# A GRU recurrence on one core: the twelve gate pieces of a step, shared out anew among its three accumulator banks

## The chip, the cores and the metric

One core of one Trainium2 chip runs the kernel. Times are device microseconds (us), the median of several runs; details come from one execution taken by the hardware profiler. TensorE is called PE, VectorE DVE, ScalarE ACT, GpSimd POOL and SyncE SP, as in the rows of the profile.

## The reference

The input x is 4 x 512 x 512. First an attention layer with conditioned normalisation is added to it, then a GRU that runs over the 512 tokens one after the other, with a hidden state of 4 x 512. Cut to the part that matters here:

```python
def cell(h, x):
    gi = x @ W_ih + b_ih
    gh = h @ W_hh + b_hh
    i_r, i_z, i_n = jnp.split(gi, 3, axis=-1)
    h_r, h_z, h_n = jnp.split(gh, 3, axis=-1)
    r = sigmoid(i_r + h_r)
    z = sigmoid(i_z + h_z)
    n = tanh(i_n + r * h_n)
    h_new = (1.0 - z) * n + z * h
    return (h_new, h_new)
...
x = x + attention(x, cond)
x = x + scan(cell, initial_state=cond, inputs=x)
```

r is the reset gate, z the update gate, n the candidate. Everything is in 32-bit floats.

## The kernel before

The attention part runs for about the first quarter of the time; the change touches nothing in it. After it come 512 **steps** of the recurrence, T = 512, one per token. The hidden state has four chunks of 128 elements; chunks 0 and 1 are **half A**, chunks 2 and 3 **half B**. The state lies transposed, the element number on the partitions and (chunk, batch) along the columns, so that it can be the stationary operand of the matmul of the next step.

**PE in a step.** `hidden_side` (L606 to L617) multiplies one half of the old state (two chunks k) by 128 columns of W_hh for one accumulator bank: for each k four matmuls of 128 columns, one in each column group of 32 (j). A 32-bit matmul leaves two records in the trace, so one call is 8 matmuls and 16 records, and a step has six calls, 96 records. The three banks of a step are `r_bank` (reset gate, all four chunks), `zna_bank` (update and candidate of half A) and `znb_bank` (update and candidate of half B). The order is: wait for half A of the state (semaphore `h_a`), then its share of r and of zna; wait for half B (`h_b`), then its share of r (`r_sum`), of zna (`zna_sum`), and both shares of znb (`znb_sum`). Behind this stands filler work for other times: a piece of the input side of a later block of 32 tokens (`gi_piece`, L448, 354 of the 512 steps) or of the rows to be sent out (`rows_of_block`, L639, 60 steps).

**DVE in a step**, in the order of its queue: transpose of r_bank into `rT` (L1003); transpose of zna_bank into `znT` (L987); the scan that forms the tanh arguments of half A from r and h_n (`candidate(0)`, L992), which writes them to a bank; the scan that forms the new state of half A (`new_state(0)`, L998, releases `h_a`); then the same three for half B: transpose of znb_bank (L987), `candidate(1)` (L992), `new_state(1)` (L998, releases `h_b`). The transposes work on 32 x 32 blocks.

**ACT in a step**: sigmoid of r, all 16 columns (L791, waits for rT); for half A sigmoid of z (L797, waits for its transpose) and tanh (L800, waits for candidate(0)); the same for half B; then `seed` (L770 and L771), which writes the input sides of the step after the next into its three banks.

The banks of even and odd steps differ (0 to 2, 3 to 5). Every engine works through its own queue in program order and waits on semaphores; there is no scheduler. In some steps DVE has an evacuation of 384 columns (L875) or an addition to the output (L979) behind `new_state(1)`, and SP issues transfers of seeds and rows.

## Time and profile before

| what | value |
| --- | --- |
| median of 3 runs | 2168.26 us (2167.17 to 2169.71) |
| the profiled execution, its own time | 2165.0 us |
| its span | 2163.1 us |
| PE busy in the span | 2109.4 us, 98% |
| DVE busy | 1243.8 us, 58% |
| ACT busy | 1120.8 us, 52% |
| granted TensorE clock, mean | 0.999 of full speed |

The span runs from the first to the last instruction of the profile; what lies outside of it is the difference of 1.9 us to the execution's own time. Matmuls are pipelined, and each of the records in the recurrence lasts 273 ns while four of them run side by side in the column groups; so the busy time of PE says that something was always in flight, not that PE could take no more. The chain of waits and the timeline of one step tell more than the shares do.

### The profile page before, as it was taken

What the parts mean: (1) busy time and instruction counts of PE and PEld (TensorE: products, weight loads), DVE (VectorE), ACT (ScalarE), POOL (GpSimd) and SP (SyncE); (2) the same over time, 40 slices, a digit from 0 to 9 for tenths busy, and PEclk for the clock granted to TensorE, in tenths of its full rate; (3) what the DMA queues carried; (4) which work ended last, traced back from release to release, by engine and by line L of the source; (5) the groups of instructions that cost most, each with busy time, mean ns of one, the idle gap of its engine ahead of it and who ended that gap; (6) DMA issues with size and microseconds to landing.
All of it is one profiled execution on the core that took longest, in us unless ns stands there. A gap on an engine that the chain in (4) does not pass through costs nothing.

```text
span 2163.1 us, 129945 instructions
## 1 busy us (share of the span) xinstructions
PE 2109.4 (98%) x58481; PEld 1696.9 (78%) x58481; DVE 1243.8 (58%) x4459; ACT 1120.8 (52%) x4603; POOL 188.5 (9%) x227
## 2 busy tenths in 40 slices
PE   8999999999999999999999999999999999999997
PEld 5665666656888888888888888888888888888776
DVE  4775756666455555555555555555555555555554
ACT  4775766655444444444444444444444444444544
POOL 4443333331000000000000000000000000000000
PEclk9999999999999999999999999999999999999999
DMA  6000000004200001000000101000000000010000
GB/s 223 1 21 2 2 21 1 2 1 137 93 26 23 27 18 29 17 26 20 27 21 23 29 18 28 17 27 18 28 17 26 20 27 23 20 31 17 24 5 13
DMA packets 47224, 62.00 MB, mean 29 GB/s; under 512 B 8240, under 2 KB 40524, under 8 KB 46668
## 3 DMA queue, kind: packets, MB, share of 16 engines
q1 hardware_dynamic: 45652, 50.38, 7.4%
q8 instruction: 460, 7.54, 1.5%
q0 software_dynamic: 528, 3.15, 0.4%
q14 instruction: 96, 0.79, 0.1%
q10 hardware_dynamic: 488, 0.15, 0.0%
HBM read 29.80 MB, written 16.78 MB: 22 GB/s over the span
## 4 chain that ended last, share of the span: by engine, by line
PE 90%; DVE 4%; ACT 3%; issue 1%; POOL 1%; DMA 0%; SPq 0%; DVEq 0%; POOLq 0%; ACTq 0%
PE ps L614 60%; PE ps L448 8%; PE ps L372 7%; PE ps L517 7%; PE ps L538 3%; PE ps L554 3%; DVE znT L987 2%; PE ps L434 2%; DVE xb L998 1%; ACT z_trip L797 1%; ACT xb L800 1%; PE ps L439 1%; PE ps L639 0%; DMA x1T<-in_L_cond_W_emb 0%; POOL qk_rs L345 0%
## 5 line engine op out<-in xcount | busy, mean ns | idle before, releaser
L614 PE MATMUL ps<-wqkv,xb 128*4 128x128 f32 x49152 | 1465.8, 273 | 30.7 <-DVE xb L998 25.0
L614 PEld LDWEIGHTS ps<-wqkv,xb 128*4 128x4 f32 x49152 | 1225.2, 87 | 248.1 <-DVE xb L998 144.1
L797 ACT ACTIVATE z_trip<-znT 128x8 f32<-128x8 f32 x1024 | 218.6, 213 | 367.5 <-DVE znT L987 367.5
L998 DVE TENSOR_TENSOR_SCAN xb<-z_trip,xb 128x24 f32<-128x24 f32 x1024 | 212.9, 208 | 260.2 <-ACT xb L800 260.2
L1003 DVE STREAM_TRANSPOSE rT<-ps 128x128 f32<-128x128 f32 x512 | 162.2, 317 | 342.2 <-PE ps L614 342.1
L987 DVE STREAM_TRANSPOSE znT<-ps 128x128 f32<-128x128 f32 x1024 | 312.7, 305 | 66.1 <-PE ps L614 5.1
L791 ACT ACTIVATE r_pair<-rT 128x16 f32<-128x16 f32 x512 | 111.7, 218 | 437.1 <-DVE rT L1003 437.1
L448 PE MATMUL ps<-wih,x1T 128*32 128x256 f32 (+1 forms) x4096 | 243.2, 326 | 1.3 <-issue 1.3
L755 ACT ACTIVATE probs<-ps,negmax 128x512 f32<-128x512 f32 x256 | 173.4, 690 | 105.6 <-DVE negmax L926 105.5
L992 DVE TENSOR_TENSOR_SCAN ps<-r_pair,znT 128x16 f32<-128x16 f32 x1024 | 204.1, 199 | 35.8 <-DVE znT L987 1.1
L517 PE MATMUL ps<-wqkv,xnT 128*128 128x384 f32 x512 | 204.4, 487 | 1.0 <-ACT xnT L701 1.0
L800 ACT ACTIVATE xb<-ps 128x16 f32<-128x16 f32 x1024 | 190.6, 186 | 21.7 <-DVE ps L992 1.0
L771 ACT ACTIVATE ps<-seeds 128x256 f32<-128x256 f32 x512 | 194.5, 380 | 0.0
L372 PEld LDWEIGHTS ps<-ident,probs 128*128 128x128 f32 x1024 | 121.9, 141 | 63.5 <-issue 25.7
L926 DVE TENSOR_REDUCE negmax<-ps 128x1 f32<-128x512 f32 x256 | 158.8, 682 | 14.9 <-PE ps L538 14.0
L770 ACT ACTIVATE ps<-seeds 128x128 f32<-128x128 f32 x512 | 141.1, 276 | 12.1 <-PE ps L625 12.1
L372 PE MATMUL ps<-ident,probs 128*128 128x128 f32 x1024 | 144.0, 274 | 2.4 <-ACT probs L755 2.2
L448 PEld LDWEIGHTS ps<-wih,x1T 128*32 128x32 f32 x4096 | 127.1, 110 | 7.8 <-issue 4.6
L345 POOL TENSOR_TENSOR qk_rs<-qk_ms,half_neg 128x8 f32<-128x8 f32 x64 | 106.7, 1668 | 11.7 <-POOL qk_ms L343 11.7
L934 DVE COPY probsT<-ps 128x512 f32<-128x512 f32 x128 | 87.8, 690 | 24.6 <-PE ps L372 24.3
L760 ACT ACTIVATE probsT<-ps 128x512 f32<-128x512 f32 x128 | 75.9, 597 | 44.8 <-PE ps L372 43.6
L554 PEld LDWEIGHTS ps<-probsT,v_sb 128*32 128x32 f32 x2048 | 52.0, 109 | 44.1 <-issue 41.1
(79 smaller groups left out, 931.3 us busy)
## 6 DMA issues: line engine op xcount, KB each, us to landing
gi_spill<-gi_image SPq DMA_DIRECT2D x64, 192.0 KB, 2.3
seeds<-gi_spill SPq DMA_DIRECT2D x226, 32.0 KB
seeds<-gi_spill SPq DMA_DIRECT2D x282, 16.0 KB
seeds<-blank SPq DMA_DIRECT2D x10, 384.0 KB, 3.3
out<-xb SPq DMA_DIRECT2D x60, 64.0 KB
wih<-in_L_cond_W_ih SPq DMA_DIRECT2D x1, 3072.0 KB, 15.2
xb<-in_x SPq DMA_DIRECT2D x3, 1024.0 KB, 5.5
seeds<-blank SPq DMA_DIRECT2D x1, 3072.0 KB, 20.8
```

The source lines that it names most:

```text
L372: return nc.tensor.transpose(dst, src, ident[:])
L448: last = nc.tensor.matmul(ps[QD * j:QD * j + QD, bank, first:first + width], x1T[:, k, b, BLK * block_no:BLK * block_no + BLK], gate_cols( ...
L517: return nc.tensor.matmul(ps[:, pj(n), 0:3 * P], xnT[:, b % 2, k, P * t:P * t + P], wqkv[:, k, :].rearrange("p (a g n) -> p a g n", a=3, g ...
L614: last = nc.tensor.matmul(ps[QD * j:QD * j + B, bank, 0:P], hist_flat[:, first:first + 3 * B - 2:3], weights, start=False, stop=False, ski ...
L755: nc.scalar.activation(probs[:, hh, :], ps[:, SC[hh], :], ACT.Exp, bias=negmax[:, m % 2, hh:hh + 1], accum_out=sums[:, m % 2, hh:hh + 1]). ...
L771: nc.scalar.activation(ps[:, zna_bank:znb_bank + 1, 0:P].rearrange("p h (g n) -> p h g n", g=2), seeds[:, step % RING, P:3 * P].rearrange( ...
L797: nc.scalar.activation(z_trip[:, 8 * half:8 * half + 8, 2], znT[:, half, 0:16:2], ACT.Sigmoid).then_inc(s[z_name], 1)
L800: nc.scalar.activation(elements(step, half).rearrange("p (e s) -> p e s", s=3)[:, :, 0:3:2], arguments(step, half)[:, 1:16:2].unsqueeze(2) ...
L987: return nc.vector.transpose(znT[:, half, :].rearrange("p (r k b s) -> p k r s b", r=4, k=4, b=B, s=2), ps[:, bank, 0:P])
L992: return nc.vector.tensor_tensor_scan(arguments(step, half), r_pair[:].rearrange("p e s -> p (e s)")[:, first:first + 16], znT[:, half, 16 ...
L998: return nc.vector.tensor_tensor_scan(next_elements(step, half), z_trip[:].rearrange("p e s -> p (e s)")[:, 24 * half:24 * half + 24], ele ...
L1003: nc.vector.transpose(rT[:], ps[:, r_bank, 0:P]).then_inc(s["rT_ready"], 1)
```

## The change

The twelve pieces of a step (three gates by four chunks, 32 columns wide for each j) stay the same, and each bank still takes four of them. They are dealt out in another way. Bank one is now `rza_bank`: reset and update of half A. Bank two is `rbna_bank`: reset of half B in its first 64 columns, candidate of half A in its last 64. Bank three, `znb_bank`, is as before. The order in which PE fills the banks is kept, as are the waits on `h_a` and `h_b`.

DVE turns rza_bank into `rzT` (128 columns), then the 64 columns of half A's candidate into `nT`, forms candidate(0), and only then turns the 64 columns of half B's reset gate into `rT`, ahead of new_state(0). It so has eight instructions in a step where there were seven. ACT takes the sigmoid of r in two pieces of 8 columns: that of half A, followed at once by the sigmoid of z of half A, both out of `rzT`; that of half B stands behind the tanh of half A and waits for `rT`. The seeds are still written by two instructions, one of 128 columns and one of 256, with the banks and pieces matched to the new dealing. The tanh arguments of half A go to bank one, those of half B to bank three.

```diff
@@ -119,8 +119,10 @@
-        rT = sb("rT", [P, P])
-        znT = sb("znT", [P, 2, P])
+        rzT = sb("rzT", [P, P])
+        nT = sb("nT", [P, P // 2])
+        rT = sb("rT", [P, P // 2])
+        znT = sb("znT", [P, P])
         r_pair = sb("r_pair", [P, 16, 2])
         z_trip = sb("z_trip", [P, 16, 3])
...
         def arguments(step, half):
-            return ps[:, step_banks(step)[1 + half], 2 * P:2 * P + 16]
+            return ps[:, step_banks(step)[2 * half], 2 * P:2 * P + 16]
...
-            def hidden_side(bank, gates, chunks, step, half):
+            def gate_pair(k, unit):
+                if unit == RB_NA:
+                    return whh[:, k, :].rearrange("p (u q) -> p u q", u=2)[:, :, 2 * P:4 * P].rearrange("p u (c j x) -> p u c j x", j=4, x=QD)
+                gates, chunks = (slice(0, 2), slice(0, 2)) if unit == RZ_A else (slice(1, 3), slice(2, 4))
+                return whh[:, k, :].rearrange("p (g c j x) -> p g c j x", c=KT, j=4, x=QD)[:, gates, chunks, :, :]
+
+            def hidden_side(bank, unit, step, half):
                 for k in (2 * half, 2 * half + 1):
                     first = step % HIST * ENTRY + 3 * (1 + B * k) + 1
                     for j in range(4):
-                        weights = whh[:, k, :].rearrange("p (g c j x) -> p g c j x", c=KT, j=4, x=QD)[:, gates, chunks, j, :]
+                        weights = gate_pair(k, unit)[:, :, :, j, :]
...
-            R_GATE, ZN_GATES = 0, slice(1, 3)
-            ALL_CHUNKS, CHUNKS_A, CHUNKS_B = slice(0, 4), slice(0, 2), slice(2, 4)
+            RZ_A, RB_NA, ZN_B = range(3)
...
-                r_bank, zna_bank, znb_bank = step_banks(step)
+                rza_bank, rbna_bank, znb_bank = step_banks(step)
                 pe.wait_ge(s["h_a"], step + 1)
                 pe.wait_ge(s["seeded"], step + 1)
-                hidden_side(r_bank, R_GATE, ALL_CHUNKS, step, 0)
-                hidden_side(zna_bank, ZN_GATES, CHUNKS_A, step, 0)
+                hidden_side(rza_bank, RZ_A, step, 0)
+                hidden_side(rbna_bank, RB_NA, step, 0)
                 pe.wait_ge(s["h_b"], step + 1)
-                hidden_side(r_bank, R_GATE, ALL_CHUNKS, step, 1).then_inc(s["r_sum"], 1)
-                hidden_side(zna_bank, ZN_GATES, CHUNKS_A, step, 1).then_inc(s["zna_sum"], 1)
-                hidden_side(znb_bank, ZN_GATES, CHUNKS_B, step, 0)
-                hidden_side(znb_bank, ZN_GATES, CHUNKS_B, step, 1).then_inc(s["znb_sum"], 1)
+                hidden_side(rza_bank, RZ_A, step, 1).then_inc(s["rza_sum"], 1)
+                hidden_side(rbna_bank, RB_NA, step, 1).then_inc(s["rbna_sum"], 1)
+                hidden_side(znb_bank, ZN_B, step, 0)
+                hidden_side(znb_bank, ZN_B, step, 1).then_inc(s["znb_sum"], 1)
...
             def seed(step):
-                r_bank, zna_bank, znb_bank = step_banks(step)
-                nc.scalar.activation(ps[:, r_bank, 0:P], seeds[:, step % RING, 0:P], ACT.Copy)
-                nc.scalar.activation(ps[:, zna_bank:znb_bank + 1, 0:P].rearrange("p h (g n) -> p h g n", g=2),
-                                     seeds[:, step % RING, P:3 * P].rearrange("p (g h n) -> p h g n", g=2, h=2),
-                                     ACT.Copy).then_inc(s["seeded"], 1)
+                rza_bank, rbna_bank, znb_bank = step_banks(step)
+                sixths = seeds[:, step % RING, :].rearrange("p (h s n) -> p h s n", h=2, s=3)
+                nc.scalar.activation(ps[:, rbna_bank, 0:P].rearrange("p (h n) -> p h n", h=2), sixths[:, :, 1, :], ACT.Copy)
+                nc.scalar.activation(ps[:, rza_bank:znb_bank + 1:2, 0:P].rearrange("p h (s n) -> p h s n", s=2),
+                                     sixths[:, :, 0:3:2, :], ACT.Copy).then_inc(s["seeded"], 1)
...
-                act.wait_ge(s["rT_ready"], step + 1)
-                nc.scalar.activation(r_pair[:, :, 1].rearrange("p (c b) -> p c b", b=B), rT[:].rearrange("p (c r) -> p c r", r=QD)[:, :, 0:B],
-                                     ACT.Sigmoid).then_inc(s["r_ready_gru"], 1)
-                for half, names in ((0, ("znaT_ready", "za_done", "va_done", "na_done")),
-                                    (1, ("znbT_ready", "zb_done", "vb_done", "nb_done"))):
-                    transposed, z_name, v_name, n_name = names
-                    act.wait_ge(s[transposed], step + 1)
-                    nc.scalar.activation(z_trip[:, 8 * half:8 * half + 8, 2], znT[:, half, 0:16:2],
-                                         ACT.Sigmoid).then_inc(s[z_name], 1)
-                    act.wait_ge(s[v_name], step + 1)
-                    nc.scalar.activation(elements(step, half).rearrange("p (e s) -> p e s", s=3)[:, :, 0:3:2],
-                                         arguments(step, half)[:, 1:16:2].unsqueeze(2).broadcast_to([P, 8, 2]),
-                                         ACT.Tanh).then_inc(s[n_name], 1)
+                def tanh(half):
+                    return nc.scalar.activation(elements(step, half).rearrange("p (e s) -> p e s", s=3)[:, :, 0:3:2],
+                                                arguments(step, half)[:, 1:16:2].unsqueeze(2).broadcast_to([P, 8, 2]),
+                                                ACT.Tanh)
+
+                act.wait_ge(s["rzaT_ready"], step + 1)
+                nc.scalar.activation(r_pair[:, 0:8, 1], rzT[:, 0:16:2], ACT.Sigmoid).then_inc(s["ra_done"], 1)
+                nc.scalar.activation(z_trip[:, 0:8, 2], rzT[:, 16:32:2], ACT.Sigmoid).then_inc(s["za_done"], 1)
+                act.wait_ge(s["va_done"], step + 1)
+                tanh(0).then_inc(s["na_done"], 1)
+                act.wait_ge(s["rbT_ready"], step + 1)
+                nc.scalar.activation(r_pair[:, 8:16, 1], rT[:, 0:16:2], ACT.Sigmoid).then_inc(s["rb_done"], 1)
+                act.wait_ge(s["znbT_ready"], step + 1)
+                nc.scalar.activation(z_trip[:, 8:16, 2], znT[:, 0:16:2], ACT.Sigmoid).then_inc(s["zb_done"], 1)
+                act.wait_ge(s["vb_done"], step + 1)
+                tanh(1).then_inc(s["nb_done"], 1)
...
-                def transpose_zn(half, bank):
+                rza_bank, rbna_bank, znb_bank = step_banks(step)
+
+                def transpose_sums(into, bank, first, blocks):
                     return nc.vector.transpose(
-                        znT[:, half, :].rearrange("p (r k b s) -> p k r s b", r=4, k=4, b=B, s=2), ps[:, bank, 0:P])
-
-                def candidate(half):
+                        into[:].rearrange("p (r k b s) -> p k r s b", r=4, k=blocks, b=B, s=2), ps[:, bank, first:first + QD * blocks])
+
+                def candidate(half, sums):
                     first = 16 * half
                     return nc.vector.tensor_tensor_scan(
                         arguments(step, half),
                         r_pair[:].rearrange("p e s -> p (e s)")[:, first:first + 16],
-                        znT[:, half, 16:32], 0.0, ALU.mult, ALU.add)
+                        sums, 0.0, ALU.mult, ALU.add)
 
...
-                dve.wait_ge(s["r_sum"], step + 1)
-                nc.vector.transpose(rT[:], ps[:, r_bank, 0:P]).then_inc(s["rT_ready"], 1)
-
-                dve.wait_ge(s["zna_sum"], step + 1)
-                transpose_zn(0, zna_bank).then_inc(s["znaT_ready"], 1)
-                dve.wait_ge(s["znaT_ready"], step + 1)
-                dve.wait_ge(s["r_ready_gru"], step + 1)
-                candidate(0).then_inc(s["va_done"], 1)
+                dve.wait_ge(s["rza_sum"], step + 1)
+                transpose_sums(rzT, rza_bank, 0, 4).then_inc(s["rzaT_ready"], 1)
+
+                dve.wait_ge(s["rbna_sum"], step + 1)
+                transpose_sums(nT, rbna_bank, P // 2, 2).then_inc(s["naT_ready"], 1)
+                dve.wait_ge(s["naT_ready"], step + 1)
+                dve.wait_ge(s["ra_done"], step + 1)
+                candidate(0, nT[:, 0:16]).then_inc(s["va_done"], 1)
+                transpose_sums(rT, rbna_bank, 0, 2).then_inc(s["rbT_ready"], 1)
                 dve.wait_ge(s["na_done"], step + 1)
                 dve.wait_ge(s["za_done"], step + 1)
                 new_state(0).then_inc(s["h_a"], 1)
 
                 dve.wait_ge(s["znb_sum"], step + 1)
-                transpose_zn(1, znb_bank).then_inc(s["znbT_ready"], 1)
+                transpose_sums(znT, znb_bank, 0, 4).then_inc(s["znbT_ready"], 1)
                 dve.wait_ge(s["znbT_ready"], step + 1)
-                candidate(1).then_inc(s["vb_done"], 1)
+                dve.wait_ge(s["rb_done"], step + 1)
+                candidate(1, znT[:, 16:32]).then_inc(s["vb_done"], 1)
                 dve.wait_ge(s["nb_done"], step + 1)
                 dve.wait_ge(s["zb_done"], step + 1)
                 new_state(1).then_inc(s["h_b"], 1)
```

On DVE, one step of the recurrence; znT, rT, rzT and nT are the transposed sums, ps the accumulator banks, xb the state's history. Before:

```order
L1003 STREAM_TRANSPOSE rT<-ps 128x128 [waits r_sum]
L987 STREAM_TRANSPOSE znT<-ps 128x4x4x2x4 [waits zna_sum]
L992 SCALAR_TENSOR_TENSOR ps<-r_pair,znT 128x16 [waits r_ready_gru,znaT_ready]
L998 SCALAR_TENSOR_TENSOR xb<-z_trip,xb 128x24 [waits za_done,na_done]
L987 STREAM_TRANSPOSE znT<-ps 128x4x4x2x4 [waits znb_sum]
L992 SCALAR_TENSOR_TENSOR ps<-r_pair,znT 128x16 [waits znbT_ready]
L998 SCALAR_TENSOR_TENSOR xb<-z_trip,xb 128x24 [waits zb_done,nb_done]
```

The same step of DVE now:

```order
L997 STREAM_TRANSPOSE rzT<-ps 128x4x4x2x4 [waits rza_sum]
L997 STREAM_TRANSPOSE nT<-ps 128x2x4x2x4 [waits rbna_sum]
L1002 SCALAR_TENSOR_TENSOR ps<-r_pair,nT 128x16 [waits ra_done,naT_ready]
L997 STREAM_TRANSPOSE rT<-ps 128x2x4x2x4
L1008 SCALAR_TENSOR_TENSOR xb<-z_trip,xb 128x24 [waits za_done,na_done]
L997 STREAM_TRANSPOSE znT<-ps 128x4x4x2x4 [waits znb_sum]
L1002 SCALAR_TENSOR_TENSOR ps<-r_pair,znT 128x16 [waits rb_done,znbT_ready]
L1008 SCALAR_TENSOR_TENSOR xb<-z_trip,xb 128x24 [waits zb_done,nb_done]
```

The second transpose is half as wide, and the other half of its bank is turned between the first candidate and the first new state; the second candidate has one more wait. On ACT, one step with the seeds at its end; r_pair and z_trip hold the gates. Before:

```order
L791 ACTIVATE r_pair<-rT 128x16 [waits rT_ready]
L797 ACTIVATE z_trip<-znT 128x8 [waits znaT_ready]
L800 ACTIVATE xb<-ps 128x8x2 [waits va_done]
L797 ACTIVATE z_trip<-znT 128x8 [waits znbT_ready]
L800 ACTIVATE xb<-ps 128x8x2 [waits vb_done]
L770 ACTIVATE ps<-seeds 128x128
L771 ACTIVATE ps<-seeds 128x2x128
```

The same step of ACT now:

```order
L803 ACTIVATE r_pair<-rzT 128x8 [waits rzaT_ready]
L804 ACTIVATE z_trip<-rzT 128x8
L798 ACTIVATE xb<-ps 128x8x2 [waits va_done]
L808 ACTIVATE r_pair<-rT 128x8 [waits rbT_ready]
L810 ACTIVATE z_trip<-znT 128x8 [waits znbT_ready]
L798 ACTIVATE xb<-ps 128x8x2 [waits vb_done]
L778 ACTIVATE ps<-seeds 128x128
L779 ACTIVATE ps<-seeds 128x2x128
```

The sigmoid of z of half A moved ahead of the candidate's transpose, and the sigmoid of half B's reset gate is an instruction of its own between the two halves.

## Rows read from the trace of the kernel before

**Rows 1.** The page: span, and the shares of the chain that ended last

```profile
span 2163.1 us, 129945 instructions
...
PE 90%; DVE 4%; ACT 3%; issue 1%; POOL 1%; DMA 0%; SPq 0%; DVEq 0%; POOLq 0%; ACTq 0%
```

**Rows 2.** Timeline (start us, us, engine, line, operation, tiles, shapes, count [idle before, releaser]), one step

```profile
1530.28 0.21 DVE L998 TENSOR_TENSOR_SCAN xb<-z_trip,xb 128x24 f32<-128x24 f32 x1 [0.25 <-ACT xb L800]
...
1531.23 0.32 DVE L1003 STREAM_TRANSPOSE rT<-ps 128x128 f32<-128x128 f32 x1 [0.74 <-PE ps L614]
...
1531.58 0.22 ACT L791 ACTIVATE r_pair<-rT 128x16 f32<-128x16 f32 x1 [0.67 <-DVE rT L1003]
1531.67 0.32 DVE L987 STREAM_TRANSPOSE znT<-ps 128x128 f32<-128x128 f32 x1
1532.02 0.21 ACT L797 ACTIVATE z_trip<-znT 128x8 f32<-128x8 f32 x1 [0.22 <-DVE znT L987]
1532.02 0.20 DVE L992 TENSOR_TENSOR_SCAN ps<-r_pair,znT 128x16 f32<-128x16 f32 x1
...
1532.26 0.19 ACT L800 ACTIVATE xb<-ps 128x16 f32<-128x16 f32 x1
1532.29 0.62 PE L448 MATMUL ps<-wih,x1T 128*32 128x128 f32 x16
1532.47 0.21 DVE L998 TENSOR_TENSOR_SCAN xb<-z_trip,xb 128x24 f32<-128x24 f32 x1 [0.25 <-ACT xb L800]
1532.60 0.29 DVE L987 STREAM_TRANSPOSE znT<-ps 128x128 f32<-128x128 f32 x1
...
1532.92 0.20 DVE L992 TENSOR_TENSOR_SCAN ps<-r_pair,znT 128x16 f32<-128x16 f32 x1
...
1533.37 0.21 DVE L998 TENSOR_TENSOR_SCAN xb<-z_trip,xb 128x24 f32<-128x24 f32 x1 [0.25 <-ACT xb L800]
...
1534.33 0.32 DVE L1003 STREAM_TRANSPOSE rT<-ps 128x128 f32<-128x128 f32 x1 [0.75 <-PE ps L614]
```

**Rows 3.** The same timeline, PE and its weight loads in the same step

```profile
1529.64 2.54 PEld L614 LDWEIGHTS ps<-wqkv,xb 128*4 128x4 f32 x96 [0.54 <-DVE xb L998]
1529.64 2.83 PE L614 MATMUL ps<-wqkv,xb 128*4 128x128 f32 x96
...
1532.74 2.83 PE L614 MATMUL ps<-wqkv,xb 128*4 128x128 f32 x96
```

**Rows 4.** Busy time of L614 by slices of 0.1 us (slice, PE busy, weight loads busy)

```profile
1530.30:1530.40 0.10, 0.10 (x12) 0.10 (x4) 1.00 0.00 0
1530.40:1530.50 0.10, 0.10 (x12) 0.01 (x2) 1.00 0.00 0
1530.50:1530.60 0.10, 0.10 (x12) 0.06 (x8) 1.00 0.00 0
1530.60:1530.70 0.10, 0.10 (x12) 0.10 (x12) 1.00 0.00 0
```

**Rows 5.** Timeline, DVE: the first and last L1003 of the steps counted below

```profile
562.53 0.32 DVE L1003 STREAM_TRANSPOSE rT<-ps 128x128 f32<-128x128 f32 x1 [0.74 <-PE ps L614]
...
2151.80 0.32 DVE L1003 STREAM_TRANSPOSE rT<-ps 128x128 f32<-128x128 f32 x1 [0.74 <-PE ps L614]
```

**Rows 6.** Groups by line between 560 and 2154 us (count | busy us, mean ns | idle before)

```profile
L987 DVE STREAM_TRANSPOSE znT<-ps 128x128 f32<-128x128 f32 x1020 | 311.5, 305 | 65.9 <-PE ps L614 5.1
...
L1003 DVE STREAM_TRANSPOSE rT<-ps 128x128 f32<-128x128 f32 x509 | 161.2, 317 | 338.8 <-PE ps L614 338.6
```

**Rows 7.** Timeline, DVE, in the attention part: a transpose of 256 columns

```profile
13.65 0.45 DVE L837 STREAM_TRANSPOSE sq<-ps 128x256 f32<-128x256 f32 x1 [2.64 <-PE ps L393]
```

**Rows 8.** Timeline: a step in which a late weight load held up the sum of half B

```profile
693.64 0.08 PEld L614 LDWEIGHTS ps<-wqkv,xb 128*4 128x4 f32 x1 [0.28 <-issue]
693.66 0.21 DVE L998 TENSOR_TENSOR_SCAN xb<-z_trip,xb 128x24 f32<-128x24 f32 x1 [0.25 <-ACT xb L800]
...
693.96 0.32 DVE L987 STREAM_TRANSPOSE znT<-ps 128x128 f32<-128x128 f32 x1
...
694.31 0.20 DVE L992 TENSOR_TENSOR_SCAN ps<-r_pair,znT 128x16 f32<-128x16 f32 x1
```

More of the change, by code:

```diff
@@ L179, in attention_gru_kernel @@
             "bias_ready", "hid_n_ready", "pairs_ready", "banks_open", "gi_done", "gi_evac", "seeded", "h_a", "h_b",
-            "r_sum", "zna_sum", "znb_sum", "rT_ready", "znaT_ready", "znbT_ready", "r_ready_gru", "va_done", "vb_done",
+            "rza_sum", "rbna_sum", "znb_sum", "rzaT_ready", "naT_ready", "rbT_ready", "znbT_ready", "ra_done", "rb_done", "va_done", "vb_done",
             "za_done", "zb_done", "na_done", "nb_done", "out_added", "rows_ps", "rows_ready",
@@ L983, in _ @@
                 m, u = divmod(step, BLK)
-                r_bank, zna_bank, znb_bank = step_banks(step)
-                def transpose_zn(half, bank):
+                rza_bank, rbna_bank, znb_bank = step_banks(step)
+                def transpose_sums(into, bank, first, blocks):
                     return nc.vector.transpose(
-                        znT[:, half, :].rearrange("p (r k b s) -> p k r s b", r=4, k=4, b=B, s=2), ps[:, bank, 0:P])
-                def candidate(half):
+                        into[:].rearrange("p (r k b s) -> p k r s b", r=4, k=blocks, b=B, s=2), ps[:, bank, first:first + QD * blocks])
+                def candidate(half, sums):
                     first = 16 * half
```

## The prediction

> **What bounds the kernel now.** Begin with the chain that ended last: it puts 90% of the span on PE [rows 1]. That share does not mean that PE could take no more, since a matmul of the recurrence lasts 0.27 us and others run beside it. So go on to the timeline of one step [rows 2, 3]. The first transposes of two steps stand at 1531.23 and 1534.33, a period of 3.10. Over the recurrence 509 such transposes, from 562.53 to 2151.80 [rows 5], make 508 periods of 3.128 on average; the usual one is 3.09 to 3.10, and the rest, 0.035 x 508 = 18 us, are scattered hold-ups of single steps.
>
> What sets 3.09? PE's own work does not, quite. The 96 records of L614 last 2.83, the last of them 0.27, so they start 0.027 apart, and four (one in each column group) take 0.108 to 0.109. A step has 24 such fours, 2.62 together. The filler piece of this step starts 2.65 behind the step's first matmul (1529.64 to 1532.29) and is 16 records, four fours, 0.44 [rows 2, 3]. PE alone would therefore need 2.62 + 0.44 = 3.06 with a filler piece and 2.62 without.
>
> The slices show a small wait within the 96: the weight loads all but stop between 1530.40 and 1530.50 and start again at about 1530.54 [rows 4]. That is 0.05 behind the end of half B's new state, 1530.28 + 0.21 = 1530.49 [rows 2]. So the share of half B is held up by `h_b`, and not only by the matmuls ahead of it. This gives a loop that can be summed from `h_b` to the next `h_b` [rows 2]:
> - end of new_state(1) to transpose of r: 0.74 (1530.49 to 1531.23)
> - to the transpose of zna: 0.44 (16 records of PE)
> - to candidate(0): 0.35
> - to new_state(0): 0.45 (scan 0.20, tanh 0.19, and three releases)
> - to the transpose of znb, right behind it on DVE: 0.13
> - to candidate(1): 0.32
> - to new_state(1) and its end: 0.45 + 0.21
>
> The sum is 3.09, the whole period. Its middle is the thing to see: half B goes round by way of half A's work, because the transpose of znb stands behind new_state(0) in DVE's queue. The sum of znb is there earlier: r's transpose starts at 0.74 and that of zna at 1.18, 16 records apart; znb needs 32 records more, 1.18 + 0.87 = 2.05 (2 x 0.437), while its transpose starts at 1532.60, 2.11 behind `h_b`. Half A has its own loop, with 0.05 from `h_a` to PE: new_state(0) ends at 1532.68, and PE starts at 1532.74 [rows 2, 3]; 32 records later, 0.87, it stands at 1533.61, where `h_b` of 1533.58 + 0.05 = 1533.63 takes over. The two loops are within 0.03 of each other.
>
> **The change, part by part.**
>
> *PE.* As many calls, records and columns, the same bank order, runs of 32 columns as before. I cost it at nothing. Which bank a gate goes to does not alter when the first, second and third bank are complete.
>
> *The narrower transpose ahead of candidate(0).* 256 columns take 0.45 [rows 7] and 128 take 0.317 [rows 6]: 0.133 for 128 columns, so 0.067 for 64. No row has 64 columns. Bounds: no cheaper (0.317), or half (0.16); I take 0.317 - 0.067 = 0.25, since both rows are the same operation out of the banks. candidate(0) then starts 0.35 - 0.067 = 0.283 behind its transpose, and new_state(0) at 1.18 + 0.283 + 0.45 = 1.913 behind `h_b`, in place of 1.98.
>
> *The sigmoid of half A's z ahead of the candidate.* Before, it ran beside candidate(0) (both start at 1532.02, 0.21 and 0.20 long) and tanh came at 1532.26 [rows 2]. Nothing is gained by moving it alone: the scan ends within 0.01 of it and bounds tanh as well. Nor does it cost: rzT is turned by 0.74 + 0.32 = 1.06, sigmoid of r by 1.06 + 0.03 + 0.22 = 1.31, that of z, 0.21 more, by 1.52 at the latest, and tanh is wanted at 1.18 + 0.283 + 0.24 = 1.70. The candidate wants r at 1.46, with 0.15 to spare. If this cover were gone, the candidate would be late by what is missing.
>
> *The transpose of half B's r.* It is added to DVE behind candidate(0), with new_state(0) queued behind it, and PE's next step behind that. DVE is free there for 0.25, while tanh runs [rows 2]. By the nearest row DVE starts an instruction that waits for nothing 0.13 behind the start of the one before (1532.47 to 1532.60), so this one runs from 1.463 + 0.13 = 1.59 to 1.84. new_state(0) is released at 1.913, 0.07 later: hidden. The bounds are a gain of nothing and a loss: begun only after the scan has ended (0.20) and as dear as 128 columns (0.32), it ends at 1.98, and new_state(0) starts at about 2.01.
>
> Here the Trainium skill has something to say against the change. Advanced Engine Details and Errata, TRN2 Errata (The Read-Write Bubble), says that on VectorE the memory latency shows between instructions and that larger tiles should be used, since each instruction pays it. By that rule splitting 128 columns into twice 64 pays the fixed part twice; the sum would get the added transpose at its full length, from the end of the scan. The rows show a fixed part too (0.317 less 0.133 for its columns), but also an overlap of 0.08 between the new state and the transpose behind it.
>
> *Sigmoid of half B's r on ACT.* It starts when rT is there and the tanh has begun, at about 1.88, and ends by 2.10; candidate(1) comes after 2.36 in any case. The seeds behind tanh of half B cost the same columns and have two steps of slack.
>
> *What is late next.* new_state(0) at 1.913 would let DVE begin the transpose of znb at 1.913 + 0.13 = 2.04, but its sum comes only at 2.054. The bound moves from DVE's queue to PE. And then something small is given back. Right behind another instruction this transpose lasts 0.29 and candidate(1) follows after 0.32; where DVE had to wait for the sum, as in one step where a weight load was late (693.96, candidate at 694.31), it lasts 0.32 and the candidate follows after 0.35 [rows 8]. The mean of 0.305 for L987 against 0.317 for L1003 is the same thing [rows 6]. I charge 0.027 for it. The loop is now 2.054 + 0.347 + 0.45 + 0.21 = 3.061, and with 2.11 + 0.32 + 0.45 + 0.21 = 3.09 for the loop before that is 0.056 - 0.027 = **0.029 less per step**.
>
> The other two limits: half A's loop is 0.067 shorter and no longer counts; PE alone needs 3.06 in the 354 steps with filler, and so allows the 3.061 to 3.065.
>
> **Sum**: 511 periods x 0.029 = 14.8 us. On the profiled execution's own time that is 2165.0 - 14.8 = 2150.2; the median of the runs lies 3.26 above it, so 2168.26 - 14.8 = **2153.5 us**. The scattered 18 us I leave as they are; one instruction more on each of DVE and ACT may add a microsecond or two, and PE's smaller slack may let a few more of them through.
>
> **The rivals.**
>
> *Faster: the transpose of znb is not delayed by its wait.* If a sum that arrives while new_state(0) still runs costs nothing, steps without filler take 3.09 - 0.052 = 3.04 (158 of them) and those with filler are bound by PE at 3.06, 0.037 less (353): 8.2 + 13.1 = 21 us, 2147. For it: the sum comes at 2.054, when the scan is not yet over. Against it: the step where a wait for the sum made the transpose 0.03 longer [rows 8]. Much below this PE does not allow.
>
> *A smaller gain: PE binds earlier.* If PE with filler needs 3.075 and not 3.06, since the hand-over between the two kinds of matmul costs something the records do not show, its 353 steps gain 0.015 to 0.02 and the others 0.03: 5 to 7 + 5, some 11 us, 2157. New hold-ups would end in the same place.
>
> *No change.* If 64 columns cost as much as 128, new_state(0) stays where it is (its cover of 0.25 still hides most of the added transpose), and so does the loop: 2168. Against it stand the 0.133 between 128 and 256 columns.
>
> *Slower: the added transpose outlasts tanh.* new_state(0) then waits for DVE, and half B's transpose with it. It decides as soon as new_state(0) is later than 1.98, that is when the added transpose ends later than 1.95 by the loop's clock, 0.11 more than forecast. By the upper bounds (both transposes 0.32, no overlap) candidate(0) stays at 1.53, the added one runs from 1.73 to 2.05, new_state(0) starts at 2.07, 0.09 late: 511 x 0.09 = 46 us, 2214. With 64 columns at 0.25 but no overlap it ends at 1.463 + 0.20 + 0.25 = 1.91, still in time.
>
> By the rule of the Trainium skill named above, without any overlap, the place would be this same rival, and its end at 1.91 shows that the rule alone, with the shorter transpose, does not turn the sign.
>
> **How the numbers follow.** The forecast, 2150 to 2157, has 0.50; the faster rival 0.18; the smaller gain 0.13; no change 0.08; slower 0.11. Within 0.2%, about what a measurement of this kernel can tell from no change, is 2163.9 to 2172.6. The chances are: faster 0.81, same 0.08, slower 0.11. The range reaches from a little under the faster rival, 2143, to 2164, and leaves out no change and slower.
>
> **What would show it.** In the profile after: transposes of nT and rT of about 0.25; new_state(0) about 0.73 behind the transpose of nT (0.80 before), with a shorter idle time ahead of it; DVE idle before the transpose of znT with PE as the releaser, and that transpose at 0.32 in nearly all steps; a usual period of 3.06 to 3.07, in steps with filler and without. The prediction is wrong if the transpose of znT still stands right behind new_state(0) at the old period, if the added transpose starts at the end of the scan and DVE no longer idles before new_state(0), or if PE's start of half B's share is later than `h_b` + 0.05.

## The result: a third of a per cent faster, less than half of what was forecast

| kernel | median us | lowest to highest | runs |
| --- | --- | --- | --- |
| before | 2167.76 | 2164.41 to 2169.71 | 7 |
| changed | 2161.22 | 2158.83 to 2166.15 | 7 |

The ratio is 0.9966, with a 95% interval of 0.9956 to 0.9975: 6.5 us less, where 14.8 were forecast (2153.5). a_again, below, gave the ratio 0.9966 again, 0.9955 to 0.9977.

The profiled execution took 2166.15 us, the slowest of the seven, with a span of 2164.4, while that of the kernel before (2165.0) lay below its median. So the two spans do not show the gain; the steps do. One step of the changed kernel, DVE's and PE's rows of the timeline, answers to [rows 2, 3]:

```profile
1530.94 0.21 DVE L1008 TENSOR_TENSOR_SCAN xb<-z_trip,xb 128x24 f32<-128x24 f32 x1 [0.25 <-ACT xb L798]
...
1531.89 0.32 DVE L997 STREAM_TRANSPOSE rzT<-ps 128x128 f32<-128x128 f32 x1 [0.74 <-PE ps L622]
...
1532.33 0.25 DVE L997 STREAM_TRANSPOSE nT<-ps 128x64 f32<-128x64 f32 x1
...
1532.61 0.20 DVE L1002 TENSOR_TENSOR_SCAN ps<-r_pair,nT 128x16 f32<-128x16 f32 x1
1532.72 0.23 DVE L997 STREAM_TRANSPOSE rT<-ps 128x64 f32<-128x64 f32 x1
...
1533.07 0.21 DVE L1008 TENSOR_TENSOR_SCAN xb<-z_trip,xb 128x24 f32<-128x24 f32 x1
1533.20 0.32 DVE L997 STREAM_TRANSPOSE znT<-ps 128x128 f32<-128x128 f32 x1
...
1533.33 2.58 PEld L622 LDWEIGHTS ps<-wqkv,xb 128*4 128x4 f32 x96 [0.24 <-DVE xb L1008]
1533.38 2.82 PE L622 MATMUL ps<-wqkv,xb 128*4 128x128 f32 x96
1533.55 0.20 DVE L1002 TENSOR_TENSOR_SCAN ps<-r_pair,znT 128x16 f32<-128x16 f32 x1
...
1534.01 0.21 DVE L1008 TENSOR_TENSOR_SCAN xb<-z_trip,xb 128x24 f32<-128x24 f32 x1 [0.25 <-ACT xb L798]
...
1534.96 0.32 DVE L997 STREAM_TRANSPOSE rzT<-ps 128x128 f32<-128x128 f32 x1 [0.74 <-PE ps L622]
```

Step by step this is the loop that the prediction had summed. nT takes 0.25, new_state(0) stands 0.74 behind it (0.80 before), rT starts 0.11 behind the scan and ends ahead of new_state(0). znT now lasts 0.32 and its candidate follows after 0.35. It stands 0.87 behind nT (1532.33 to 1533.20), which is the time of 32 records of PE (2 x 0.437): the bound has moved from DVE's queue to the sum of znb, as forecast. The idle time of DVE before it, one of the signs that the prediction named, hardly shows, because new_state(0) still runs when the sum comes. The period is 3.07 (1531.89 to 1534.96); over all 511 periods, taken from one new_state(0) to the next, the median is 3.068 us where it was 3.095. The groups by line and shape between 560 and 2154 us say the same of all steps, and answer to [rows 6]:

```profile
L997 DVE STREAM_TRANSPOSE rzT<-ps 128x128 f32<-128x128 f32 x509 | 162.2, 319 | 347.1 <-PE ps L622 347.0
L997 DVE STREAM_TRANSPOSE znT<-ps 128x128 f32<-128x128 f32 x509 | 161.8, 318 | 8.3 <-PE ps L622 7.6
L997 DVE STREAM_TRANSPOSE nT<-ps 128x64 f32<-128x64 f32 x509 | 127.8, 251 | 63.1 <-PE ps L622 4.4
L997 DVE STREAM_TRANSPOSE rT<-ps 128x64 f32<-128x64 f32 x510 | 116.4, 228 | 0.3
```

But the mean tells something else. The first and the last rzT of the same 509 steps, from the timeline, answer to [rows 5]:

```profile
562.15 0.32 DVE L997 STREAM_TRANSPOSE rzT<-ps 128x128 f32<-128x128 f32 x1 [0.74 <-PE ps L622]
...
2153.03 0.32 DVE L997 STREAM_TRANSPOSE rzT<-ps 128x128 f32<-128x128 f32 x1 [0.74 <-PE ps L622]
```

1590.88 / 508 = 3.132, where it was 3.128. In what follows the **usual period** is the median one, and the **hold-ups** (the prediction's scattered hold-ups) are the time of all steps beyond 511 times the usual period. They were 17.0 us and are now 32.3. The account of the two profiled executions closes: 511 x (3.068 - 3.095) = -13.8, hold-ups +15.3, together +1.5; the recurrence went from 1598.6 to 1600.1.

Where do they sit? One of them in the timeline, weight loads of PE ("issue" marks time in which the engine waited for nothing that the profile shows):

```profile
1176.90 0.15 PEld L622 LDWEIGHTS ps<-wqkv,xb 128*4 128x4 f32 x5 [0.23 <-DVE xb L1008]
...
1177.35 0.65 PEld L622 LDWEIGHTS ps<-wqkv,xb 128*4 128x4 f32 x27 [0.30 <-issue]
```

In the middle of a half's share, after the fifth of 32 loads, PE stops for 0.30 us with no semaphore to wait for. The list of who waited for whom, 560 to 2120 us (total us, times, longest), has for this line before:

```profile
PEld ps L614 <- issue: 7.8, 24, 0.8
```

and after:

```profile
PEld ps L622 <- issue: 21.2, 63, 0.8
```

### The profile page after: what moved, and what is told of

It is laid out like the page before. It is cut to its first block, busy times and chain, and to the rows that moved or that the text cites. A ratio compares the mean times of both kernels' runs of the same rounds, so it can differ in the third digit from the quotient of the medians.

```text
span 2164.4 us, 131481 instructions
## 1 busy us (share of the span) xinstructions
PE 2115.6 (98%) x58481; PEld 1721.8 (80%) x58481; DVE 1301.0 (60%) x4971; ACT 1143.0 (53%) x5115; POOL 188.2 (9%) x227
## 3 DMA queue, kind: packets, MB, share of 16 engines
q8 instruction: 460, 7.54, 1.5%
## 4 chain that ended last, share of the span: by engine, by line
PE 92%; DVE 4%; ACT 2%; issue 1%; POOL 1%; DMA 0%; SPq 0%; DVEq 0%; POOLq 0%; ACTq 0%
PE ps L622 61%; PE ps L450 8%; PE ps L374 7%; PE ps L519 7%; PE ps L540 3%; PE ps L556 3%; PE ps L436 2%; DVE nT L997 1%; DVE xb L1008 1%; DVE ps L1002 1%; ACT xb L798 1%; PE ps L441 1%; PE ps L646 1%; DMA x1T<-in_L_cond_W_emb 0%; POOL qk_rs L347 0%
## 5 line engine op out<-in xcount | busy, mean ns | idle before, releaser
L622 PE MATMUL ps<-wqkv,xb 128*4 128x128 f32 x49152 | 1483.5, 273 | 26.0 <-DVE xb L1008 18.9
L622 PEld LDWEIGHTS ps<-wqkv,xb 128*4 128x4 f32 x49152 | 1251.5, 87 | 224.2 <-DVE xb L1008 142.4
L997 DVE STREAM_TRANSPOSE rzT<-ps 128x128 f32<-128x128 f32 x512 | 163.2, 319 | 350.5 <-PE ps L622 350.5
L803 ACT ACTIVATE r_pair<-rzT 128x8 f32<-128x8 f32 x512 | 107.8, 211 | 446.8 <-DVE rzT L997 446.8
L450 PE MATMUL ps<-wih,x1T 128*32 128x256 f32 (+1 forms) x4096 | 251.0, 326 | 0.9 <-issue 0.7
L810 ACT ACTIVATE z_trip<-znT 128x8 f32<-128x8 f32 x512 | 109.4, 214 | 193.9 <-DVE znT L997 193.7
L997 DVE STREAM_TRANSPOSE znT<-ps 128x128 f32<-128x128 f32 x512 | 162.8, 318 | 8.3 <-PE ps L622 7.6
L997 DVE STREAM_TRANSPOSE nT<-ps 128x64 f32<-128x64 f32 x512 | 128.5, 251 | 63.4 <-PE ps L622 4.4
L450 PEld LDWEIGHTS ps<-wih,x1T 128*32 128x32 f32 x4096 | 133.5, 110 | 8.1 <-issue 4.7
L997 DVE STREAM_TRANSPOSE rT<-ps 128x64 f32<-128x64 f32 x512 | 116.9, 228 | 0.3
L1002 DVE TENSOR_TENSOR_SCAN ps<-r_pair,nT 128x16 f32<-128x16 f32 x512 | 102.3, 200 | 19.4 <-DVE nT L997 2.0
L1002 DVE TENSOR_TENSOR_SCAN ps<-r_pair,znT 128x16 f32<-128x16 f32 x512 | 102.3, 200 | 17.9
L808 ACT ACTIVATE r_pair<-rT 128x8 f32<-128x8 f32 x512 | 107.9, 211 | 0.4 <-DVE rT L997 0.4
```

What stands on the lines that cost most here:

```text
L450: last = nc.tensor.matmul(ps[QD * j:QD * j + QD, bank, first:first + width], x1T[:, k, b, BLK * block_no:BLK * block_no + BLK], gate_cols( ...
L622: last = nc.tensor.matmul(ps[QD * j:QD * j + B, bank, 0:P], hist_flat[:, first:first + 3 * B - 2:3], weights, start=False, stop=False, ski ...
L997: return nc.vector.transpose(into[:].rearrange("p (r k b s) -> p k r s b", r=4, k=blocks, b=B, s=2), ps[:, bank, first:first + QD * blocks])
L1002: return nc.vector.tensor_tensor_scan(arguments(step, half), r_pair[:].rearrange("p e s -> p (e s)")[:, first:first + 16], sums, 0.0, ALU. ...
```

## The experiments

**What the trace suggested.** The weight loads of a step follow each other without a semaphore, but for the first of each half's share. Elsewhere two of them start 0.03 us apart. I counted from the trace's records the **stops** there, at which one starts over 0.15 us behind the one ahead of it: 44 before, 84 after. Beyond the 0.03 us that each has anyway, they come to 12.4 us before and 28.4 after, so their growth of 16.0 is about the 15.3 of the hold-ups. Their ends lie at one distance from something: the queue that carries instructions. The profile's page of the changed kernel:

```profile
q8 instruction: 460, 7.54, 1.5%
```

7.54 MB in 460 packets are 16.4 KB each; for 58481 matmuls and as many weight loads that is 64 B for each, 256 in a packet, a **block**. The median stop ends 1.43 us behind the end of such a packet, before as after (a tenth ends before 1.33 and 1.26, a tenth beyond 1.56 and 1.58). The place of the stops in the row of instructions says the same. Numbered in the order of their starts, all of PE's records in the trace (117749, with 787 that the busy counts leave out; 460 blocks of 256 are 117760) have 80 of the 84 stops at number 193 or 194 of every 256, and 41 of the 44 before. So the stops sit at the border of a block. In the recurrence PE crosses 418 such borders and is held up at about every fifth, where before it was every tenth.

Three theories followed. **Theory 1, supply**: PE uses up its blocks of instructions faster than they arrive, and a shorter step makes it so more often. **Theory 2, slack**: PE's time has 0.01 us left per step with filler, and delays that were there before now pass through. **Theory 3**: the added instructions of DVE and ACT have hold-ups of their own.

Each row is a median of 4 to 12 executions beside executions of the kernel before on the same chip, whose median was 2168.74 us for a_again, a_nofill, b_nofill and deal_alone and 2171.61 for the last three. Usual period, hold-ups and stops are those of the one profiled execution. a_nofill, b_nofill, a_halfcols and a_halfgroups leave out part of the input side, so their output is not the reference's; they serve as measurements only.

| run | median us | ratio to before, interval | usual period | hold-ups us | stops |
| --- | --- | --- | --- | --- | --- |
| before (profile above) | | | 3.095 | 17.0 | 44 |
| a_again | 2161.54 | 0.9966 (0.9955 to 0.9977) | 3.066 | 30.8 | 83 |
| a_nofill | 2138.58 | 0.9862 (0.9842 to 0.9883) | 3.065 | 6.2 | 11 |
| b_nofill | 2154.26 | 0.9934 (0.9918 to 0.9951) | 3.093 | 7.2 | 5 |
| deal_alone | 2167.97 | 0.9997 (0.9984 to 1.0009) | 3.093 | 21.0 | 56 |
| a_halfcols | 2162.68 | 0.9967 (0.9952 to 0.9983) | 3.067 | 28.8 | 84 |
| a_halfgroups | 2138.59 | 0.9853 (0.9833 to 0.9874) | 3.065 | 4.9 | 10 |
| a_spread | 2161.53 | 0.9957 (0.9941 to 0.9973) | 3.067 | 31.4 | 96 |

**a_again**

> The changed kernel once more, as the yardstick of this call. Its hold-ups (all time that steps take beyond the usual 3.067 us, 32 us in the profile after, 17 us beyond 3.096 before) should again be clearly more than before. Every theory: 2161 us, within 3; usual step period 3.067.

It came out so: the hold-ups of the first profile were no accident.

**a_nofill and b_nofill**: the filler in the steps cut to its last part.

```diff
-                    gi_piece(n, b, i, GI_BANKS[b % 2])
+                    if i == 5:
+                        fill_end(n, b, GI_BANKS[b % 2])
```

`fill_end` does the last four matmuls alone (k = 3, candidate columns).

> The changed kernel with PE's filler in the steps left out: of the 32 matmuls that make the input side of one batch and block, 28 are not done and 4 stay, so the output is not the reference's. Theory 1, PE's instruction supply (PE uses up its 16 KB blocks of instructions faster than they come; a step has 192 PE instructions without filler, 208 to 224 with): nearly all hold-ups go, 565.5 us outside the recurrence + 511 x 3.067 + about 3 = 2136 us. Theory 2, slack of PE's time (PE has 0.01 us left per step with filler, so that delays of any origin pass through): the same 2136. Theory 3, the added instruction on DVE and on ACT brings hold-ups of its own: they stay, 2144 or more, and the profile shows them on DVE and ACT.

> The kernel before with the same 28 of 32 filler matmuls left out. Theories 1 and 2: hold-ups nearly gone, 565.5 + 511 x 3.094 + 3 = 2150 us, and the difference to the changed kernel without filler is the full 14 to 15 us of the prediction. Theory 3: the same 2150 here, but only 6 to 7 us between the two.

Between the two lie 15.7 us, the whole of the forecast's 14.8 and a little more, and the hold-ups are few in both. Theory 3 falls: DVE and ACT of a_nofill have their added instructions still. Theories 1 and 2 are not told apart yet.

**a_halfcols and a_halfgroups**, which do that. The first leaves PE's instructions and takes away its time, the second the reverse.

```diff
 a_halfcols:
+                if narrow:
+                    width = width // 2
+                    cols = (lambda j: ...[:, gates, 0:2, j, :])
...
 a_halfgroups:
-                for j in range(4):
+                for j in range(groups):
```

`groups` is 2 in the steps of the recurrence.

> The changed kernel with the filler matmuls of the steps at half their width (64 and 128 columns for 128 and 256; half of the input side is not computed, so the output is not the reference's). As many PE instructions in a step, but 0.22 us less PE time where there is filler. Theory 1, PE's instruction supply: the hold-ups stay as in the changed kernel, some 25 to 30 us, and the time within 3 us of it, 2161. Theory 2, slack of PE's time: the hold-ups fall below those before (17 us), 2150 or less.

> The changed kernel with the filler done in two of the four column groups only (half of it is not computed, so the output is not the reference's). Half the filler's PE instructions, but each group is busy as long as before, so PE's time of a filler piece stays at about 0.44 us. Theory 1: the hold-ups fall to between those of the kernel without filler and those of the changed one, some 5 to 12 us, so 2140 to 2149. Theory 2: they stay, 2161 within 3.

The answer is clear. Less time on PE changes nothing: 2162.68. Fewer instructions give all of it: 2138.59, as fast as without the filler (2138.58), and even a little under what theory 1 had put. The same list of waits, 560 to 2120 us, a_halfcols:

```profile
PEld ps L626 <- issue: 21.7, 67, 0.7
```

and a_halfgroups:

```profile
PEld ps L622 <- issue: 1.1, 5, 0.3
```

The timelines show that each edit took away the one thing and left the other. In a_halfcols sixteen records of 64 columns take 0.41 us where sixteen of 128 took 0.62 [rows 2]:

```profile
1534.58 0.41 PE L454 MATMUL ps<-wih,x1T 128*32 128x64 f32 x16
```

The idle time of the weight loads ahead of the next step grew there from 0.03 us in the changed kernel to 0.13 (medians, pieces of 16 records; 0.24 in both for pieces of 8). In a_halfgroups eight records of 128 columns stand where sixteen were, 0.61 us long:

```profile
1532.83 0.61 PE L450 MATMUL ps<-wih,x1T 128*32 128x128 f32 x8
1533.20 2.58 PEld L622 LDWEIGHTS ps<-wqkv,xb 128*4 128x4 f32 x96
```

So theory 1 holds, and theory 2 falls. All 84 stops of a_halfcols lie at the border of a block (number 193 or 194 of 256) too. How near the edge this is can be worked out. In a stretch with filler a step has (4 x 208 + 2 x 224) / 6 = 213 PE instructions; a block of 256 lasts 256 / 213 x 3.095 = 3.71 us before, 3.68 in the changed kernel and, with 203 instructions, 3.87 in a_halfgroups. At 3.71 there are 44 stops, at 3.68 there are 84, at 3.87 there are 10. In the profiles the mean period hardly moves while the instructions stay as many: 3.128 us before, 3.131 and 3.126 in the two profiles of the changed kernel, 3.123 in a_halfcols. By the medians of all executions it did fall, by 6.5 / 511 = 0.013, since the profiled execution of before was one of the shorter ones.

**deal_alone**: bank two turned at once, as before the change.

```diff
-                transpose_sums(nT, rbna_bank, P // 2, 2).then_inc(s["naT_ready"], 1)
+                transpose_sums(rnT, rbna_bank, 0, 4).then_inc(s["naT_ready"], 1)
...
-                transpose_sums(rT, rbna_bank, 0, 2).then_inc(s["rbT_ready"], 1)
```

> The changed kernel with bank two turned in one transpose of 128 columns, as before, instead of twice 64: the new dealing of the gates alone, seven DVE instructions in a step. The prediction's account: candidate(0) 0.067 us later, so new_state(0) at 1.98 behind h_b and a period of 3.09 to 3.10, no gain: 2166 to 2169 us. Rival, the gain comes from sigmoid of z being early or from the dealing: period stays at 3.067 to 3.08, 2155 to 2161 us.

No gain. Its timeline, DVE, has the old distances: 0.35 from the transpose to candidate(0), and znT at 0.29 again:

```profile
1531.17 0.32 DVE L996 STREAM_TRANSPOSE rnT<-ps 128x128 f32<-128x128 f32 x1
1531.52 0.20 DVE L1001 TENSOR_TENSOR_SCAN ps<-r_pair,rnT 128x16 f32<-128x16 f32 x1
1531.97 0.21 DVE L1007 TENSOR_TENSOR_SCAN xb<-z_trip,xb 128x24 f32<-128x24 f32 x1 [0.25 <-ACT xb L797]
1532.10 0.29 DVE L996 STREAM_TRANSPOSE znT<-ps 128x128 f32<-128x128 f32 x1
```

So the new dealing and the earlier sigmoid of z bring nothing by themselves; the whole gain comes with the 64 columns less ahead of candidate(0).

**a_spread**: the same filler over 28 of 32 steps.

```diff
-LEAD = 12
+LEAD = 14
...
-            return 6 * (b - 1) if n == 1 else BLK * (n - 1) - LEAD + 6 * b
+            return 6 * (b - 1) if n == 1 else BLK * (n - 1) - LEAD + 7 * b
```

> The changed kernel with the same filler dealt over seven steps for each batch in place of six (28 of 32 steps; six pieces of 4 matmuls and one of 8 for four of 4 and two of 8; it starts two steps earlier, and the seeds are fetched one step later). The whole computation is done. Theory 1: peaks of 224 PE instructions in a step are halved in number, hold-ups fall by a third or so, 2150 to 2157 us. Theory 2: four-matmul pieces of 128 columns leave 0.22 us more, a similar gain. Rival: hold-ups go by the total of instructions alone, no change, 2161.

The rival that goes by the total was right: 2161.53, and 31.4 us of hold-ups with 96 stops; the fall that theory 1 had put here did not come. Evening out the peaks buys nothing that can be measured.

**r_twice and r_thrice**: the slower rival, priced. The added transpose once and twice more, into unused tiles. One execution each.

```diff
                 transpose_sums(rT, rbna_bank, 0, 2).then_inc(s["rbT_ready"], 1)
+                transpose_sums(spare[0], rbna_bank, 0, 2)
 r_thrice also:
+                transpose_sums(spare[1], rbna_bank, 0, 2)
```

> The changed kernel with the added transpose of 64 columns done once more into an unused tile, behind candidate(0). The prediction's slower rival gives the price: nothing until new_state(0) starts later than 1.98 behind h_b (it stands at 1.91). A second transpose at a spacing of 0.15 to 0.23 puts it at 1.93 to 2.03: period 3.07 to 3.14. If the place does not matter at all, 3.067.

> The changed kernel with the added transpose of 64 columns done two more times into unused tiles. With one more (r_twice) new_state(0) kept its place, and the second stood 0.151 behind the first. The third then stands at 0.151 behind that, and DVE is ready for new_state(0) another 0.151 later, 0.108 later than it starts now, so beyond the 0.07 at which the slower rival begins to count. Half B's transpose then follows right behind (0.325 to the candidate, not 0.352) and the period is 3.13 to 3.14. If the place of the added transpose does not matter, 3.067.

r_twice took 2161.45 us, r_thrice 2164.59; the usual periods are 3.066 and 3.068. In r_twice the second transpose starts 0.151 behind the first (median) and new_state(0) keeps its place. r_thrice did not come out as expected (3.13 to 3.14). DVE's timeline:

```profile
1531.93 0.25 DVE L998 STREAM_TRANSPOSE nT<-ps 128x64 f32<-128x64 f32 x1
1532.21 0.20 DVE L1003 TENSOR_TENSOR_SCAN ps<-r_pair,nT 128x16 f32<-128x16 f32 x1
1532.32 0.23 DVE L998 STREAM_TRANSPOSE rT<-ps 128x64 f32<-128x64 f32 x1
1532.47 0.34 DVE L998 STREAM_TRANSPOSE spare<-ps 128x64 f32<-128x64 f32 x2
1532.73 0.17 DVE L1009 TENSOR_TENSOR_SCAN xb<-z_trip,xb 128x24 f32<-128x24 f32 x1
1532.82 0.30 DVE L998 STREAM_TRANSPOSE znT<-ps 128x128 f32<-128x128 f32 x1
1533.15 0.20 DVE L1003 TENSOR_TENSOR_SCAN ps<-r_pair,znT 128x16 f32<-128x16 f32 x1
```

new_state(0) stands 0.80 behind nT, so it is 0.06 to 0.07 late, not 0.108: the two spare transposes last 0.34 together, so they stand only 0.13 apart. It is itself shorter (0.17 for 0.21), znT follows after 0.09, and the candidate comes 1.22 behind nT, just as in the changed kernel (1532.33 to 1533.55). So new_state(0) can be 0.06 late and cost nothing, as the margin of about 0.07 has it; the rival's price beyond that was not reached by these two runs and stays an estimate.

**a_wide, b_wide and a_pairs**: the whole computation with fewer PE instructions. For blocks 2 to 15 one 128 x 256 matmul per step (the tokens of all four batches gathered by GpSimd), or two of 64 columns' width, takes the place of 4 or 8 in column groups.

```diff
 a_wide and b_wide:
+                last = nc.tensor.matmul(ps[:, bank, 0:2 * P], wide_hid[:, P * k:P * k + P], columns,
+                                        start=(k == 0), stop=(k == KT - 1))
 a_pairs:
+                for h in range(2):
+                    last = nc.tensor.matmul(ps[64 * h:64 * h + 64, bank, 0:2 * P], wide_hid[:, P * k + 64 * h:P * k + 64 * h + 64], columns,
+                                            start=(k == 0), stop=(k == KT - 1), tile_position=(0, 64 * h))
```

The spills, evacuations and biases of these blocks are cut to match.

> The changed kernel with the whole computation, but with PE's filler for blocks 2 to 15 done by 24 matmuls of 128 x 256 for a block (the 32 tokens of all four batches, gathered by one copy on GpSimd, as the stationary operand) in place of 128 matmuls in column groups. PE's time of a filler piece is about the same (0.43 us), its instructions fall from 16 or 32 per step with filler to 4. Spills are cut by gate columns, 24 transfers for a block. Theory 1, PE's instruction supply: the hold-ups fall to the level of the kernel without filler (4 to 7 us), 2138 to 2143 us. Theory 2, slack of PE's time: no fewer hold-ups than in the changed kernel, 2161. Against the gain: the wider weight loads, more and smaller transfers.

> The kernel before with the same new filler, the whole computation. Theory 1: 2152 to 2157 us, and the gate change is worth its full 14 to 16 us once the supply no longer holds PE up. If the gate change is worth 7 us in itself: 7 us between the two.

> The new filler of a_wide, the whole computation, with each 128 x 256 matmul done as two side by side in column groups of 64 (the tokens of two batches each). 8 PE instructions per step with filler, against 4 there and 16 to 32 in the changed kernel. a_wide lost 0.30 us in each step with filler to two gaps without a waiting semaphore, 0.22 ahead of the 128-wide matmul and 0.33 behind it, while its hold-ups were few. If these gaps come only with the whole array's width, they go: period 3.07, hold-ups 4 to 7 us, 2138 to 2143 us. If they come with every change of the column groups' width, they stay: period with filler near 3.36, 2235 to 2250 us.

a_wide took 2242.85 us (1.034, 1.0324 to 1.0357), b_wide 2249.51 (1.037, 1.0354 to 1.0386), a_pairs 2227.18 (1.0281, 1.0267 to 1.0295). No expectation had put such times for the first two, and a_pairs came between its two. The supply trouble is nearly gone (12, 6 and 10 stops), but something dearer is in its place. The weight loads in the timeline of a_wide:

```profile
1541.91 0.30 PEld L681 LDWEIGHTS ps<-wih,wide_hid 128*128 128x128 f32 x2 [0.22 <-issue]
...
1542.54 2.51 PEld L672 LDWEIGHTS ps<-wqkv,xb 128*4 128x4 f32 x96 [0.33 <-issue]
```

and of a_pairs, with new_state(0) of DVE:

```profile
1463.95 0.21 DVE L1084 TENSOR_TENSOR_SCAN xb<-z_trip,xb 128x24 f32<-128x24 f32 x1
1463.95 0.20 PEld L682 LDWEIGHTS ps<-wih,wide_hid 128*64 128x64 f32 x4 [0.22 <-issue]
1464.53 2.51 PEld L672 LDWEIGHTS ps<-wqkv,xb 128*4 128x4 f32 x96 [0.39 <-DVE xb L1084]
```

Two gaps of the weight loads stand in each step with such filler, 0.22 ahead of the wider matmul and 0.33 to 0.39 behind it. The second is not the wait on DVE that the row names: new_state(0) ends at 1464.16, and the load starts 0.37 later, where it is 0.05 in the changed kernel (1533.28 to 1533.33). Nor is all of it new, as the changed kernel has 0.24 of idle time there in steps with a piece of 8 records; what the gaps cost is the period of these steps, 3.36 and 3.32 for 3.07. The Trainium skill names this: TensorEngine Tiling (Array Packing), Key Properties, says that changing the tiling mode drains TensorE. The trace agrees in that both gaps stand where the group width changes, while between L622 and L450 of the changed kernel, groups of 32 on both sides, there is no gap as the first; a_pairs has both going from groups of 32 to groups of 64. No run changed the width alone, so this cause rests on the place of the gaps.

b_wide was to price the gate change without the supply limit. Between a_wide and b_wide lie 6.7 us, the figure of its second possibility, but this test does not decide: the 336 steps with the new filler take 3.36 in both, and only the other 175 go from 3.10 to 3.07, some 5 us. a_nofill and b_nofill stay the test of it. The full computation has no version here that beats the changed kernel.

## Why the prediction came out as it did

- **What bounds the step**: right. The loop from `h_b` by way of half A on DVE is confirmed by deal_alone and by the period after.
- **The narrower transpose, 0.25**: right, 0.251. **The sigmoids and the added transpose hidden**: right; rT stands 0.11 behind the scan (0.13 assumed), lasts 0.23, and new_state(0) is where it was put. The prediction cites the Trainium skill (Advanced Engine Details and Errata, The Read-Write Bubble) for a latency that shows between instructions. Read as no overlap at all, this does not agree with the trace: rT starts 0.09 before the scan ends (1532.72 against 1532.81), and in r_twice the next 64-column transpose follows after 0.15 us.
- **The 0.027 given back when znT waits for PE**: right. Half B's transpose alone lasted 291 ns in the median before (the 305 of [rows 6] mixes both halves) and lasts 318 now, and its candidate follows after 0.352 instead of 0.325. The faster rival, that this wait costs nothing, is out.
- **0.029 less per step, 511 times**: right for the step that nothing holds up, 0.027 to 0.029 in every profile of the changed kernel with its added transpose.
- **"The scattered 18 us I leave as they are"**: this term was mis-sized, and it is the reason that 6.5 us came and not 14.8. The hold-ups grew by 14 to 15 us in the profiles of the kernel and, by the medians, by about 14.8 - 6.5 = 8. The sentence that PE's smaller slack may let a few more through had the direction and the wrong cause: a_halfcols takes 0.21 us off the matmuls of a piece and loses none of them. The range reached to 2164 and so took this in by its width, not by this term.
- **PE alone needs 3.06**: not tested, and beside the point. The usual period with filler is 3.07, but it stays so in a_halfcols, where PE's matmuls are shorter, so PE's time does not bind it. PE has a second limit, its instructions per us, which I did not look for. The page of the profile of before had it: 7.54 MB on q8, and among the waits 24 of PEld for issue. The Trainium skill, Runtime: NRT & Kernel Launch, Instruction fetch mechanics, says that the stream is refilled in 16 KiB blocks and that crossing a block is mostly hidden. The size agrees with this trace (16.4 KB). That it is mostly hidden does not, as PE stops at every fifth border: removing the instructions of half the filler took away 23 us.
- **The rivals**: "a smaller gain: PE binds earlier" came nearest (2157), but not by its mechanism, the hand-over between matmuls. No change is refuted by 0.251, the slower rival by its margin.

Two things stay open. One is what decides how late a block is. Both the transfer and its start differ ahead of a stop: in the changed kernel the packet took 1.24 us in the median and started 164 of PE's records before the border, at the other borders 1.05 us and 192 records; no run changed either. The other is the difference between the profiles' growth of the hold-ups and the medians'; the profiled execution of before lay 2.8 us below the median of its kernel, that of the changed kernel 4.9 us above.

## What to carry to other kernels

When a loop of waits is shortened in a kernel of many small matmuls, work out two loads of PE and not one: its time, and its instructions per us. Waits of the weight loads for "issue", in the middle of a row of matmuls that no semaphore guards, are the sign that the second is near its edge, and then part of a shortening can be given back; here it was more than half. To test it, take away instructions at the same time, and time at the same instructions.

## What the hardware showed that I had not expected

- PE ran dry of instructions at some 213 per 3.07 us, with 84 stops in the recurrence, and hardly at 203 (10 stops). The stops sit at the border of every 256th instruction and end 1.4 us behind the end of a 16.4 KB packet.
- Where the width of PE's column groups changes, 32 to 64 or 128 and back, the weight loads pause for 0.22 and 0.33 to 0.39 us; a step with one such change and back takes 0.25 to 0.30 us more.
- Transposes of 64 columns out of the banks that wait for nothing start 0.13 to 0.15 us apart, though each lasts 0.21 to 0.25.
